# A decoder block on one core: the next tile's split and square behind the evacuation of the turned q and k

### Which function is being tuned?

```python
rw = _gating(hidden_states, sim_matrix, gates)          # normalized rows @ normalized columns, 16 experts, softmax
q = jnp.einsum('bte,bted->btd', rw, jnp.einsum('btc,ecd->bted', hidden_states, q_proj))
k = ...                                                  # the same with k_proj
v = ...                                                  # the same with v_proj
scale = 1.0 / jnp.sqrt(jnp.asarray(HEAD_DIM, dtype=q.dtype))          # 64
scores = jnp.einsum('bqd,bkd->bqk', q, k) * scale
scores = jnp.where(causal, scores, -jnp.inf)
attn = jnp.einsum('bqk,bkd->bqd', jax.nn.softmax(scores, axis=-1), v)
mixed = attn[:, :, None, :] * rw[..., None]
return jnp.einsum('bted,edc->btc', mixed, o_proj)
```

### Which lines change?

The steps "split" and "square" of the next tile stand behind "p 0" of the present tile and "turn" of the one before, instead of ahead of both. On ScalarE, which has no part in "p", they stand behind the evacuation of q and k. VectorE has a part in neither of the moved steps; TensorE neither. GpSimd has the second part of "split" and the sums behind "p 1", "p 3" and "p 5", none of "p 0" or "turn". So ScalarE's order is the one that changes.

```diff
     order = [
-        ("load", after), ("split", nxt), ("square", nxt),
-        ("p", now, 0), ("turn", one), ("out", two), ("p", now, 1),
+        ("load", after), ("p", now, 0), ("turn", one), ("split", nxt), ("square", nxt), ("out", two), ("p", now, 1),
         *[("score", one, c) for c in keys],
```

### Where does the old version spend its time?

The page is one execution under the profiler, slowest core; times in us unless marked ns, Lnnn a source line. Parts: engine busy times, 40 slices in busy tenths (PEclk is TensorE's granted clock), DMA queues, the critical chain, the costliest instruction groups (busy, mean ns, idle before and its releaser), DMA issues. The chain is left out here.

```text
span 4492.8 us, 65435 instructions
## 1 busy us (share of the span) xinstructions
PE 4115.9 (92%) x20596; PEld 2370.4 (53%) x20596; DVE 2571.8 (57%) x4094; ACT 1714.3 (38%) x3120; POOL 1774.8 (40%) x1251
## 2 busy tenths in 40 slices
PE   7999899989999998999799989997998599999998
PEld 5344643554364436444544464446443477777776
DVE  4563466346445646674667466756674556565564
ACT  2554255335524552443244324442444322222222
POOL 0323121312222133675367535753663243444443
PEclk9999899989999999999999989998999799999998
DMA  3321322142123224222422242223220300000000
GB/s 96 76 69 42 104 50 53 51 109 50 50 71 86 56 81 137 65 56 91 119 56 57 90 113 62 52 95 108 66 43 20 139 24 27 30 29 30 29 29 12
DMA packets 136379, 294.73 MB, mean 66 GB/s; under 512 B 19856, under 2 KB 37904, under 8 KB 136016
## 3 DMA queue, kind: packets, MB, share of 16 engines
q1 hardware_dynamic: 125520, 272.93, 22.5%
q10 hardware_dynamic: 10496, 17.31, 1.1%
HBM read 145.74 MB, written 43.25 MB: 42 GB/s over the span
## 5 line engine op out<-in xcount | busy, mean ns | idle before, releaser
L1159 ACT ACTIVATE probs_a<-half_a 128x512 f32<-128x512 f32 x2048 | 1123.8, 595 | 992.5 <-PE half_a L958 464.4
L955 PE MATMUL half_a<-stack_a 97*128 97x512 f32 x2048 | 873.3, 485 | 79.6 <-ACT probs_a L1159 48.4
L1396 DVE TENSOR_REDUCE mx_a<-wide_a 128x1 f32<-128x1024 f32 x512 | 604.5, 1220 | 535.6 <-PE wide_a L906 529.9
L1392 DVE CUSTOM_DVE_ANT_0 wide_a<-wide_a,mask_q_a 128x1024 f32<-128x1024 f32 x512 | 619.8, 1245 | 286.6 <-PE wide_a L906 273.2
L906 PE MATMUL wide_a<-stack_a 96*128 96x512 f32 x2048 | 676.1, 435 | 52.1 <-DVE mx_a L1392 19.8
L955 PEld LDWEIGHTS half_a<-stack_a 97*128 97x128 f32 x2048 | 377.8, 194 | 623.4 <-ACT probs_a L1159 356.1
L795 POOL TENSOR_TENSOR psums_a<-psums_a,probs_a 128x1024 f32<-128x1024 f32 x232 | 557.5, 2423 | 140.0 <-ACT probs_a L1159 115.3
L1785 PE MATMUL work_e<-w_in_e,x_e 128*128 128x512 f32 x2304 | 574.2, 401 | 18.5 <-DVEq L2041 11.2
L889 PE MATMUL acc_a<-probs_a,v_a 128*32 128x512 f32 x4096 | 555.0, 613 | 3.1 <-ACT u_a L1130 3.0
L906 PEld LDWEIGHTS wide_a<-stack_a 96*128 96x128 f32 x2048 | 377.7, 194 | 233.2 <-issue 64.3
L1785 PEld LDWEIGHTS work_e<-w_in_e,x_e 128*128 128x128 f32 x2304 | 430.0, 191 | 120.5 <-issue 20.3
(11 more groups left out here) (244 smaller groups left out, 4586.7 us busy)
## 6 DMA issues: line engine op xcount, KB each, us to landing
stack_a<-qk_a SPq DMA_DIRECT2D x336, 256.0 KB, 4.9
y_a<-x SPq DMA_DIRECT2D x8, 2048.0 KB, 8.9
x<-y_a SPq DMA_DIRECT2D x8, 2048.0 KB, 8.5
mstage_a<-mask SPq DMA_DIRECT2D x32, 512.0 KB, 4.1
mstage_a<-mask_t SPq DMA_DIRECT2D x32, 512.0 KB, 4.2
stack_a<-first_a SPq DMA_DIRECT2D x48, 256.0 KB, 4.7
stage_a<-x_t SPq DMA_DIRECT2D x20, 512.0 KB, 3.7
x_t<-xts_late_a ACTq DMA_DIRECT2D x10, 1024.0 KB, 8.0
```

Source lines behind the costliest of these rows:

```text
L955: last = pe.matmul(bank[:, :], stack[0:3 * DH + 1, s, 2 + h, kt * P:(kt + 1) * P], stack[0:3 * DH + 1, s, h, c * CH:(c + 1) * CH], start=T ...
L1159: act.activation(probs[:, kt % 2 * 2 + h, c * CH:(c + 1) * CH], bank[:, :], ACT.Exp, scale=SCALE).then_inc(free, 1)
L1392: dve.tensor_tensor_reduce(bank[:, :], bank[:, :], mask_q[:, t, :], 1.0, -3e38, ALU.add, ALU.max, mx[:, p % 3, n:n + 1]).then_inc(free, 1)
L1396: dve.tensor_reduce(mx[:, p % 3, n:n + 1], bank[:, :], AX.X, ALU.max).then_inc(free, 1)
```

### How long did it take before?

| | |
|---|---|
| median of 3 runs | 4486.38 us (4477.06 to 4491.97) |
| the profiled execution | 4494.6 us, span 4492.8 us |
| mean granted TensorE clock | 0.961 of full speed |
| TensorE matmul busy, whole span | 4115.9 us (92%) |
| VectorE, ScalarE, GpSimd busy | 57%, 38%, 40% |
| stretch 4100 to 4300 us (experts): TensorE, VectorE, ScalarE, GpSimd busy | 195.04, 119.08, 55.97, 83.73 of 200 us |

### Did it help?

About level: a run takes 0.21% less time than it did.

The changed kernel takes 4474.22 us (median of 20 runs, 4467.42 to 4486.49), the kernel before 4485.25 us (median of 20, 4477.06 to 4491.97): a difference of 11.0 us. The measured ratio is 0.9979, 95% interval 0.9972 to 0.9986, which is 9 us (6 to 13). It is faster, by less than the 0.3% beyond which the largest chance stood.

The account below looks back on a forecast made before the run. The prediction took TensorE to set the pace in the experts' layer, except for its wait before the score product. Gains of 12.9 and 1.4 us, 14.3 in sum, less about 1 us, gave 4473 us, 0.3% faster, range 4462 to 4485.

Parts of the forecast that it names:

- the largest chance: Whole kernel: faster by over 0.3%, chance 0.5, against 0.44 for within 0.3% and 0.06 for slower by over 0.3%.
- the term that was too small: Tiles with two key halves: thinner margin for the probabilities than about 1.2 us, so about 1 us taken off the gain.
- The prediction's first step: Score product: evacuations start 1.43 us earlier, so 24 short waits of 0.54 us each, 12.9 us in all, go.
- In the opening 6.02 us shrink by about 1.4: Experts' opening: a weight chunk still stands ahead of the evacuation, so the 6.02 us wait shrinks only by about 1.4.
- TensorE is then bound by its own work: Experts' tiles: with the score's whole wait gone, TensorE's own work sets the pace again.
- The feared way to a slower kernel: GpSimd's later split stretches VectorE's residual addition and statistics: 0.8 us lost in 31 tiles, 25 us against 14 gained, 4497 us.
- The forecast gain of 13.3 us: Experts' layer: 12.9 us of short waits plus 1.4 in the opening, 14.3 us, less about 1 us.

### Why was the prediction right, and the term that was too small?

**The main cause.** ScalarE works its list in order, and the split and square of the next tile stood between the routing's exponential and the evacuation of q and k that TensorE's score product waits for. With both moved behind it the kernel went from 4485.25 to 4474.22 us (ratio 0.9979, 0.9972 to 0.9986), and the score's 24 waits behind the opening, 12.9 us in all, are gone from the trace. With both left behind but 1.9 us of copies that nobody reads put in their old place, the waits were back (15.7 us) and the kernel took 4494.99 us, 1.0018 of the time before. With the square alone moved, and so GpSimd's part of the split where it had been, the ratio was 0.9976. So it is when the evacuation comes, not where split and square lie.

**The prediction's first step: the score's whole wait goes, since the evacuation starts 1.43 us earlier and no wait was above 0.8.** It held: not one of the 24 is left. It starts even 1.58 us earlier against the exponential, 0.19 us behind its end in place of 1.77. The margin is wide: with the split alone or the square alone moved behind the evacuation, too, no wait of the score was left but the opening's.

**In the opening 6.02 us shrink by about 1.4.** They became 4.49 us, 1.53 less.

**TensorE is then bound by its own work, less about 1 us for tiles with two key halves.** This is the step that was mis-sized. From the first score to the last the traces go from 874.4 to 864.4 us, and two parts of these 10.0 are not the change's. The 24 matmuls of the last output product took 7.36 us at a granted clock of 0.77 in the one and 5.74 us at 1.00 in the other, 1.6 us of gain; both stood behind a wait of 1.5 us. The slot in which they lie took 25.6 us with the square alone moved and 24.0 in the old order with VectorE's operations rewritten, so it does not follow the order. And the slot at the turn from the second batch to the third went from 31.10 to 31.95 us, at a granted clock of 0.95 and 0.89, behind an idle of TensorE of some 3.5 us in both. That leaves 9.2 us for 12.9 us of waits taken away: not 1 us but 3.7 were given back. In the batch looked at by slots, 3.68 us of waits gave 2.54 us; the slots with five and six key blocks gave 0.06 of 0.98. With 1.5 us from the opening the trace gives 10.7 us where 13.3 were forecast; the medians give 11.0.

**Where the rest went.** TensorE lost most of it in tiles with two key halves, at two places. The larger is the one that the prediction took its 1 us off for, the probabilities, which it said an earlier TensorE finds ready no sooner: their turning took 1.05 us more in the third batch, and the first two batches are like it. The other is the mix, at which TensorE lost 0.50 us in that batch. The prediction gave the mix no price of its own, though TensorE already waited 5.0 us for it in the kernel before. In the first slot, with one key block, the score's wait of 0.71 us went and the one for the mix grew from 0.87 to 1.54; what holds it there was not looked for.

Ahead of both stands VectorE, which with two key halves takes the larger of two maxima (for the exponentials) and adds two totals (for the mix), single columns both. These operations were held until GpSimd's running addition ended. In the kernel after, 13 of the 16 additions of totals met a GpSimd addition that was already under way and ended within 0.02 us of its end, however long that took, up to 1.19 us; the three that met none took 0.16. GpSimd's addition in the tile with five key blocks started 15.37 us behind the routing's exponential in the kernel before and 15.35 in the kernel after, so its start is set by VectorE's and ScalarE's chain; an earlier TensorE only lengthened the hold, from 0.86 to 1.18 us. The Trainium skill, "SBUF — State Buffer", section "SBUF: two separate sides", says that a VectorE operation with two SBUF inputs and a GpSimd operation that reads SBUF exclude each other for a whole instruction. The trace agrees.

A reduction over one tile of two columns took 0.154 to 0.157 us in all 16 cases, 15 of them while a GpSimd addition ran. With the two operations so written, the changed kernel took 4468.35 us (ratio 0.9958, 0.9945 to 0.9972), the old order 0.999 (0.998 to 1.0) of the time before. Between these two the order was worth 13.1 us from first to last score, outside the turns of the batches, for 12.6 us of waits: in sum nothing is given back any more. That the hold lay at these operations is thus shown. With five key blocks the maximum was not held (0.16 us), only the addition (1.18); with six both were (0.69 and 0.99). The reductions exchange the instruction together with its inputs, and which of the two sets VectorE free was not run apart. In the tile with five key blocks the turning of the probabilities stays at 0.66 us with the reductions too, 0.19 above the kernel before.

**The feared way to a slower kernel**, that GpSimd's later split would stretch VectorE's residual addition and statistics, did not happen. The split's GpSimd part ran from 4107.49 to 4108.76, and the addition at 4107.95 took 0.68 us and the statistics 0.69, as before. Each of the two has one SBUF input at most, the addition's other being in PSUM, and neither was held.

**The chances.** 0.5 stood on faster by over 0.3% and 0.44 on less. The forecast gain of 13.3 us lay at that bound; what was given back put the kernel at 0.21%, with the interval up to 0.28%. That the 4473 us forecast lie 1.2 us from the measured median is in part luck: the gain was put 2.3 us too high, and 1.1 of these were made good by the start from a median of three runs, 4486.38 us, where twenty give 4485.25.

### What carries over to other kernels?

In an in-order engine's list, look at what stands between the last thing that another engine needs and the next: a wait of half a microsecond in each slot was the price of work that nobody needed soon. Before the waits are summed up as the gain, go by the slot and ask which engine ends second there, above all where a few slots have steps that the others lack. When a tiny operation of VectorE scatters as here, between 0.16 and 1.2 us, compare its end with that of GpSimd's operation: if the two ends coincide it is held, not slow. A reduction with one SBUF input was free of it here.

### What did the runs show of the hardware?

The hold by GpSimd falls on operations of a single column: 128x1 with 128x1 took from 0.16 to 1.19 us, the reduction of 128x2 never more than 0.157. It is counted as VectorE's busy time, so no wait in the profile names it; only the ends, 4149.14 us for VectorE and 4149.12 for GpSimd, show it.
